# Plain fp32 products in the preparation, queries turned tile by tile inside attention, and weight loads two in flight

### What is the reference?

```python
q = (layernorm(x) @ Wq + bq) * scale
k, v = split(cond @ Wkv + bkv)            # 16 heads of 16
q, k = fq_sym(q, axis=-1), fq_sym(k, axis=-1)
v = fq_sym(v, axis=tokens)
attn = fq_unsigned(softmax(einsum('bhqd,bhkd->bhqk', q, k)))
x = x + tanh(g) * (einsum('bhqk,bhkd->bhqd', attn, v) @ Wp + bp)
x = x + tanh(g2) * moe(layernorm(x))      # scatter by expert, gate, up, down, gather
```

### Which lines change?

The preparation multiplies fp32 operands directly: the high and low halves, the tiles that held them and the instructions that made them are gone, and one product stands where there were three. All rows of the keys are turned before attention as before, but of the queries only the first tile is (two groups of eight heads). The other seven tiles' rows are turned in fourteen pieces of eight transposes inside attention, at the steps in `TURN_AT`, each copied out by VectorE one step later; `q_rows` therefore lives on through attention. The addition of the projection's bias to x moves from the preparation into attention's steps 4, 8, 12 and 16. The shared experts' weights are loaded at step 76. The nine weight pieces behind the last scores wait for the piece before the last one, on two semaphores in turn.

```diff
-            actT_hi = sb("actT_hi", [P, KD, T], F32R, prep)
-            actT_lo = sb("actT_lo", [P, KD, T], F32R, prep)
...
-        def mm3(pe, out, l_hi, l_lo, r_hi, r_lo, start=True, stop=True, **kw):
-
-            pe.matmul(out, l_hi, r_hi, start=start, stop=False, **kw)
-            pe.matmul(out, l_hi, r_lo, start=False, stop=False, **kw)
-            return pe.matmul(out, l_lo, r_hi, start=False, stop=stop, **kw)
...
-        FIRST_ACT, FIRST_DVE = 9, 12
-        STACK_ON_ACT = [i < FIRST_ACT or i >= FIRST_DVE and i % 5 in (0, 2) for i in range(2 * HEADS0)]
+        STACKS = HEADS0 + 2
+        STACK_ON_ACT = [i not in (8, 9, 10, 13, 14, 16) for i in range(STACKS)]
...
+        def q_turned(t, hh):
+
+            return qstack[:, t // TH, hh * 8:(hh + 1) * 8, t % TH * P:(t % TH + 1) * P]
+
         def stack_out(copy, i):
-            ps, h = bank16(4 + i % 4, BF16), i % HEADS0
+            ps = bank16(4 + i % 4, BF16)
             if i < HEADS0:
-                return copy(kstack[:, h, :], ps)
-            return copy(qstack[:, :, h, :], ps.rearrange("p (f n) -> p f n", f=2))
+                return copy(kstack[:, i, :], ps)
+            return copy(q_turned(0, i - HEADS0), ps.rearrange("p (h n) -> p h n", h=8))
+
+        def q_tile_turned(pe, ps, t, hh):
+
+            for i in range(8):
+                last = pe.transpose(ps[:, i * P:(i + 1) * P],
+                                    q_rows[:, t * HEADS0 + hh * 8 + i, :, :].rearrange("p r d -> p (r d)"), identb[:, :])
+            return last
...
-                pool.wait_ge(c1["wkv_hi"], 1)
-                pool.tensor_tensor(wkv_lo[:, :, :], wkv_raw, wkv_hi[:, :, :].bitcast(F32),
-                                   ALU.subtract).then_inc(c1["wkv_lo"], 1)
...
-                pool.tensor_tensor(x[:, :, :], x[:, :, :], bp_b[:, :].unsqueeze(1).to_broadcast([P, NT, D]), ALU.add)
...
-                act.activation(wkv_hi[:, :, :], wkv_raw, ACT.Copy).then_inc(c1["wkv_hi"], 1)
-                act.wait_ge(ld["ctxT"], 32)
-                for k in range(KD):
-                    act.activation(actT_hi[:, k, :], ctxT[:, k, :], ACT.Copy).then_inc(c1["ctx_hi"], 1)
-                act.wait_ge(ld["wq"], 16)
-                act.activation(wq_hi[:, :, :], wq_raw, ACT.Copy).then_inc(c1["wq_hi"], 1)
...
-                for k in range(KD):
-                    dve.wait_ge(c1["ctx_hi"], k + 1)
-                    dve.tensor_tensor(actT_lo[:, k, :], ctxT[:, k, :], actT_hi[:, k, :].bitcast(F32),
-                                      ALU.subtract).then_inc(c1["ctx_lo"], 1)
...
-                for k in range(KD):
-                    for n in range(NH):
-                        u = k * NH + n
-                        dve.wait_ge(c1["x_hi"], u + 1)
-                        cut = slice(n * BANK, (n + 1) * BANK)
-                        dve.tensor_tensor(actT_lo[:, k, cut], bank(4 + u), actT_hi[:, k, cut].bitcast(F32),
-                                          ALU.subtract).then_inc(c1["x_lo"], 1)
...
                 quantize(HD0 ** -0.5)
-
-                stacks(0, FIRST_ACT + 2)
-                rest(q_rows, (1, 2), 2)
-                stacks(FIRST_ACT + 2, FIRST_DVE)
-                lowest(q_rows, 3, (4, 5), 6, 2)
-                dve.wait_ge(c1["low"], 2)
-                repeat(q_rows, (7,), 6).then_inc(c1["rows"], 1)
-                stacks(FIRST_DVE, HEADS0)
-
+                stacks(0, 11)
+                rest(q_rows, 2)
                 for c in range(KD):
                     dve.wait_ge(c1["vt_ps"], c + 1)
                     dve.tensor_copy(v16[:, :, c * P:(c + 1) * P],
                                     bank16(2 + c, BF16).rearrange("p (t n) -> p t n", t=NT)).then_inc(c1["v16"], 1)
-                stacks(HEADS0, 2 * HEADS0)
+                stacks(11, 15)
+                dve.tensor_scalar(out_scale[:, :], sv[:, :], 1.0 / PMAX, None, ALU.mult)
+                lowest(q_rows, 3, 6, 2)
+                first, others = slice(0, HEADS0), slice(HEADS0, NT * HEADS0)
+                repeat(q_rows, (1, 2), 0, first)
+                repeat(q_rows, (4, 5), 3, first)
+                dve.wait_ge(c1["low"], 2)
+                repeat(q_rows, (7,), 6, first).then_inc(c1["rows"], 1)
+                repeat(q_rows, (1, 2), 0, others)
+                stacks(15, STACKS)
+                repeat(q_rows, (4, 5), 3, others)
+                repeat(q_rows, (7,), 6, others)
...
-                def project_tokens(w_hi, w_lo, ps, banks, sb_):
+                def project_tokens(act_T, w, ps, banks, sb_, turned=None):
 
                     for u in range(NT // 2):
                         if u >= banks:
                             pe.wait_ge(sb_, u - banks + 1)
+                        if turned is not None and u % 2 == 0:
+                            pe.wait_ge(turned, KD * (u // 2 + 1))
                         for j in range(2):
                             tt = slice((2 * u + j) * P, (2 * u + j + 1) * P)
                             for k in range(KD):
-                                last = mm3(pe, bank(u % banks)[:, j * D:(j + 1) * D], actT_hi[:, k, tt],
-                                           actT_lo[:, k, tt], w_hi[:, k, 0:D], w_lo[:, k, 0:D],
-                                           start=k == 0, stop=k == KD - 1)
+                                last = pe.matmul(bank(u % banks)[:, j * D:(j + 1) * D], act_T[:, k, tt], w[:, k, 0:D],
+                                                 start=k == 0, stop=k == KD - 1)
                         last.then_inc(ps, 1)
...
-                pe.wait_ge(c1["rows"], 3)
-                for i in range(HEADS0, 2 * HEADS0):
+                pe.wait_ge(c1["rows"], 2)
+                for i in range(HEADS0, STACKS):
                     stack(i)
...
+        TURN_AT = (2, 6, 10, 14, 18, 22, 26, 30, 34, 36, 62, 64, 66, 68)
...
-                shared_in(0)
                 loaded = 0
                 for s in range(STEPS):
                     turn(s)
+                    if s == TURN_AT[-1] + 8:
+                        sp.wait_ge(c2["q_ps"], len(TURN_AT))
+                        shared_in(0)
                     if s in (70, 86):
                         sp.wait_ge(c2["scores"], STEPS // 2)
-                        tiles_in(0, 16 + (s - 70) // 4, 4, cw["gu0"])
+                        tiles_in(0, 16 + (s - 70) // 4, 4, gu0[loaded % 2])
                         loaded += 1
                 sp.wait_ge(c2["scores"], STEPS)
                 for first in (0, 4, 8, 12, 24, 28, 32, 36, 40):
                     if first == 32:
                         sp.wait_ge(c2["out_ps"], STEPS)
-                    sp.wait_ge(cw["gu0"], 16 * loaded)
-                    tiles_in(0, first, 4, cw["gu0"])
+                    sp.wait_ge(gu0[loaded % 2], 16 * (loaded // 2))
+                    tiles_in(0, first, 4, gu0[loaded % 2])
                     loaded += 1
...
+                    if t and head % 8 == 0:
+                        pe.wait_ge(c2["q"], 2 * t - 1 + head // 8)
...
+                def q_transposed(j):
+
+                    pe.wait_ge(c2["q"], j)
+                    if TURN_AT[j] > 4 * HEADS0 - 4:
+                        pe.wait_ge(cp["ranked"], 1)
+                    q_tile_turned(pe, bank16(1, BF16), 1 + j // 2, j % 2).then_inc(c2["q_ps"], 1)
...
+                    if s in TURN_AT:
+                        q_transposed(TURN_AT.index(s))
...
+                def q_out(j):
+
+                    dve.wait_ge(c2["q_ps"], j + 1)
+                    dve.tensor_copy(q_turned(1 + j // 2, j % 2),
+                                    bank16(1, BF16).rearrange("p (h n) -> p h n", h=8)).then_inc(c2["q"], 1)
+
                 for s in range(STEPS):
                     row_max(s)
+                    if s - 1 in TURN_AT:
+                        q_out(TURN_AT.index(s - 1))
...
+                    if s in (4, 8, 12, 16):
+                        two = x[:, UNIT[s // 4 - 1], :]
+                        pool.tensor_tensor(two, two, bp_b[:, :].unsqueeze(1).to_broadcast([P, 2, D]),
+                                           ALU.add).then_inc(cp["bp"], 1)
```

More of the change, by code:

```diff
@@ L13 @@
 F32 = mybir.dt.float32
-F32R = mybir.dt.float32r
 F16 = mybir.dt.float16
@@ L103, in build @@
         ctxT = sb("ctxT", [P, KD, T])
-        with ExitStack() as prep:
-            actT_hi = sb("actT_hi", [P, KD, T], F32R, prep)
-            actT_lo = sb("actT_lo", [P, KD, T], F32R, prep)
         xT = sb("xT", [P, KD, T])
@@ L205, in build @@
         with ExitStack() as prep:
[L206 to L209, removed]
             bq_b = sb("bq_b", [P, D], F32, prep)
@@ L214, in build @@
             tok2 = sb("tok2", [P, NT, D], F32, prep)
-            q_rows = sb("q_rows", [P, NT * HEADS0, PAIRS, HD0], BF16, prep)
             amax = sb("amax", [P, NT * HEADS0], F32, prep)
@@ L224, in build @@
         pT = sb("pT", [P, PT_RING, NT, P], F16, attention0)
+        q_rows = sb("q_rows", [P, NT * HEADS0, PAIRS, HD0], BF16, attention0)
         attention0.close()
```

(135 more changed lines are left out.)

4 lines of the change are left out of this document (removed).

### What does the profiler show before the change?

The page is one execution under the profiler, slowest core; times in us unless marked ns, Lnnn a source line. Parts: engine busy times, 40 slices in busy tenths (PEclk is TensorE's granted clock), DMA queues, the critical chain, the costliest instruction groups (busy, mean ns, idle before and its releaser), DMA issues.

```text
span 927.2 us, 20304 instructions
## 1 busy us (share of the span) xinstructions
PE 741.1 (80%) x5759; PEld 546.4 (59%) x5759; DVE 540.2 (58%) x1325; ACT 447.7 (48%) x1065; POOL 480.0 (52%) x524
## 2 busy tenths in 40 slices
PE   4637787787878588799999999973778577999974
PEld 4634445454445466577777777752556466887863
DVE  5997886977868364344444444427785543544435
ACT  4445777676666411244444444432665214666650
POOL 4342766588788854043343333336516673565650
PEclk9867777765565589799999999995798798999997
DMA  8903997999999977566665666637902835665638
GB/s 272 381 3 87 178 170 141 159 186 209 211 185 189 226 235 256 181 201 191 198 196 183 195 194 189 190 106 297 348 2 100 222 142 163 187 192 182 199 109 317
DMA packets 221973, 175.53 MB, mean 189 GB/s; under 512 B 146586, under 2 KB 200810, under 8 KB 220842
## 3 DMA queue, kind: packets, MB, share of 16 engines
q1 hardware_dynamic: 207866, 132.52, 56.5%
q0 software_dynamic: 13728, 41.17, 12.2%
q10 hardware_dynamic: 272, 0.52, 0.2%
HBM read 87.92 MB, written 52.69 MB: 152 GB/s over the span
## 4 chain that ended last, share of the span: by engine, by line
PE 32%; DMA 16%; POOL 15%; DVE 10%; issue 10%; ACT 5%; SPq 2%; POOLq 0%; DVEq 0%; ACTq 0%
PE psum L985 12%; PE psum L1018 9%; POOL y_dram L1695 7%; DMA pT<-p 6%; DMA W<-in_wffn 6%; ACT e L1156 4%; POOL p L1672 3%; POOL xs_dram L1685 3%; DVE nmax L1300 3%; PE psum L952 2%; PE psum L997 2%; DMA W<-y_dram 2%; PE psum L856 1%; DMA y_dram<-ybuf,idxi 1%; DVE stats L264 1%
## 5 line engine op out<-in xcount | busy, mean ns | idle before, releaser
L1695 POOL DMA_INDIRECT y_dram<-ybuf,idxi x174 | 167.4, 962 | 228.9 <-ACT ybuf L1205 203.7
L1479 DVE COPY hT<-psum 88x256 f32<-88x256 f32 (+2 forms) x214 | 74.2, 347 | 205.9 <-PE psum L997 203.6
L985 PE MATMUL psum<-W,xTs 128*128 x696 | 193.6, 401 | 0.0
L1300 DVE TENSOR_REDUCE nmax<-psum 128x1 f32<-128x1024 f32 x128 | 153.8, 1221 | 41.9 <-PE psum L856 25.2
L1156 ACT ACTIVATE e<-psum,nmax 128x1024 f32<-128x1024 f32 x128 | 142.5, 1114 | 65.8 <-POOL p L1672 44.0
L1672 POOL TENSOR_SCALAR p<-e 128x1024 f16<-128x1024 f32 x128 | 133.6, 1043 | 70.3 <-ACT e L1156 43.8
L856 PE MATMUL psum<-kstack,qstack 128*128 128x512 bf16 x256 | 113.2, 540 | 30.1 <-ACT e L1156 28.3
L1205 ACT ACTIVATE ybuf<-psum,dot 128x256 f32<-128x256 f32 x174 | 82.4, 473 | 111.0 <-PE psum L1018 110.9
L1685 POOL DMA_INDIRECT xs_dram<-xaug,posi x112 | 109.9, 982 | 37.3 <-issue 32.8
L985 PEld LDWEIGHTS psum<-W,xTs 128*128 128x128 f32 x696 | 114.7, 191 | 20.5 <-issue 0.5
L1195 ACT ACTIVATE sg<-psum 128x176 f32<-128x176 f32 (+2 forms) x214 | 60.9, 285 | 130.7 <-PE psum L985 65.2
(11 more groups left out here) (241 smaller groups left out, 1165.7 us busy)
## 6 DMA issues: line engine op xcount, KB each, us to landing
xs<-xs_dram SPq DMA_DIRECT2D x174, 160.0 KB, 2.7
W<-in_wffn SPq DMA_DIRECT2D x17, 1024.0 KB, 8.1
xs_dram<-zeros SPq DMA_DIRECT2D x2, 5120.0 KB, 26.7
oT<-in_wffn SPq DMA_DIRECT2D x96, 88.0 KB
osb_v<-in_wffn SPq DMA_DIRECT2D x94, 88.0 KB
W<-y_dram SPq DMA_DIRECT2D x6, 1024.0 KB, 6.7
W<-y_dram SPq DMA_DIRECT2D x8, 768.0 KB, 9.1
W<-in_wffn SPq DMA_DIRECT2D x4, 768.0 KB
```

Source lines behind the costliest of these rows:

```text
L985: last = pe.matmul(out, xTs[:, n % 2, k, :], Wv[layer][:, k, :, :, bass.DynSlice(of_block[q][0], 1), :], start=k == 0, stop=k == KD - 1)
L1300: dve.tensor_reduce(nmax[:, s % S_RING:s % S_RING + 1], bank(s_bank(s), 2), AX.X, ALU.max, negate=True).then_inc(c2["max"], 1)
L1695: pool.indirect_dma_start(y_dram[layer][:, :], bass.IndirectOffsetOnAxis(idxi[:, slot:slot + 1], 0), ybuf[:, b % Y_RING, :], None).then_in ...
```

### How long did it take before?

| | before |
|---|---|
| median of 3 runs | 932.03 us (929.45 to 934.66) |
| profiled execution, its own time | 928.97 us |
| profiled execution, span | 927.2 us |
| granted TensorE clock, mean | 0.838 |
| busy: TensorE, VectorE, ScalarE, GpSimd | 80%, 58%, 48%, 52% |
| chain that ended last: TensorE, transfers, GpSimd, VectorE, issue, ScalarE | 32%, 16%, 15%, 10%, 10%, 5% |

### Did it help?

Run time stayed within half a per cent, up by 0.49%.

The changed kernel takes 934.91 us (median of 26 runs) against 930.37 us for the kernel before (26 runs beside it). The ratio is 1.0049, with a 95% interval of 1.0034 to 1.0064: slower by half a per cent. The forecast was 923 us, range 909 to 938, with 0.62 on faster. The time lies inside the range and on the wrong side.

A forecast was written before the change was run, and what follows sets the result against it. VectorE was taken to pace the preparation, turns to hold its maxima in attention, and weight loads and scatters to bound the stretch behind: 932 - 14 (preparation) + 10 (turns) - 5 (loads) = 923 us, range 909 to 938.

The forecast's parts named there:

- The preparation ends 14 us earlier: Preparation, paced by VectorE: attention's first scores, at 82.8 us before, would start some 14 us earlier (4 + 3 + 1 + 6).
- 8 and 6: Preparation: 4 + 3 + 1 us for wait, subtractions and moved output scale; 6 us for about nine of VectorE's ten copies leaving.
- 4 for a wait: Preparation: VectorE's 8.9 us wait for ScalarE's high half goes; put at 4 us, since loads explain only about half.
- 3 for the two subtractions that go: Preparation: VectorE's two subtractions making low halves (3.3 and 2.5 us) go; counted as 3 us in the sum.
- 1 for a moved instruction: Preparation: the output scale is moved, counted as 1 us won.
- The turns cost attention 10 us: Attention: fourteen turns each hold VectorE's next maximum by scores, transposes and copy, less slack; 10 us given back.
- the forecast's discount: Attention: slack taken off a turn's 0.6 + 0.7 + 0.7 us, leaving 1 us per early turn and little per late one.
- the 1 us charged: Attention: cost the forecast put on each of the ten early turns, after slack.
- The late turns cost little: Attention: the four late turns were charged little, against 1 us for each early turn.
- Two weight pieces in flight bring 5 us: Weight loads behind attention: two in flight gain 8 us or more, only about 5 counting because the next step awaits scatters.
- The strongest way to the other side: Attention: each turn stalls VectorE its full 2 us without slack, 28 us lost, giving 941 us; slower had chance 0.18.
- 19 won: Whole kernel: gains set against 28 us of stalls, with 14 us from the preparation and 5 from the weight loads.
- The clock: TensorE's granted clock, 0.838 in the mean before, could add to either side; no size or chance of its own.

### Why was the prediction wrong?

A turn is eight transposes of query rows on TensorE and one copy of their result on VectorE; the change moved fourteen turns from the preparation into attention. The main cause: the copies stand on VectorE ahead of the next row maximum and each waits 2.04 us there (28.6 us over 14) for transposes that TensorE issues behind a later step's scores. Attention, from its first exp to its last, went from 225.3 to 250.1 us. Moving only the copies, by two row maxima, brought it to 228.1 us and the kernel to 912.5 us; turning all queries ahead of attention brought it to 226.2 us and the kernel to 919.8 us.

Point by point:

- **The preparation ends 14 us earlier: near in the sum (12.5 us), by luck in the terms.** First scores at 70.3 us instead of 82.8 us. With all queries turned there, and the rest of the change kept, they came at 79.8 us, so dropping the halves and rearranging the work gave 3.0 us, and the fourteen turns moved out gave 9.5 us, where the forecast had put 8 and 6: two errors that nearly cancel. Its 8 were 4 for a wait, 3 for the two subtractions that go (5.8 us of work; why only 3 of it counted was not said) and 1 for a moved instruction. The 4 us of earlier start were given back by the products. TensorE starts on the keys at 7.8 us instead of 12.4 us, but VectorE can quantize them from 19.57 us instead of 20.42 us, since the sixteen fp32 products kept TensorE busy for 9.5 us, with 1.6 us of waiting for VectorE between them, up to their last copy-out at 18.84 us, where the 48 fp32r ones had needed 7.3 us (12.39 to 19.69 us). VectorE's collisions with GpSimd, told in the last section, cost it about 6.0 us here and about 5.4 us in the old kernel, so they took little of the gain.
- **The turns cost attention 10 us: the step that failed.** The mechanism was the right one: a copy between two maxima that waits for scores and transposes. Its size was not. The forecast summed 0.6 us for scores, 0.7 us for transposes and 0.7 us for the copy, and then took half of it off as slack, for the ten early turns, and nearly all of it for the four late ones. At the clock granted there (0.69 on average) scores took 1.01 us in a turn read from the trace, and the transposes 1.06 us in ten of the fourteen, so that the wait alone was 2.04 us and with the copy a turn held VectorE for 2.7 us. The forecast's 0.6 and 0.7 us are close to what scores and transposes take at the higher of the two levels (0.61 us each), and the old kernel had been granted 0.72 in these steps. Against a variant without turns in attention, the loss was 23.9 us, 1.7 us a turn: 14.9 us over steps 0 to 36, with nine turns (67.6 - 52.7), 4.3 us over steps 60 to 72, with the four late ones (25.0 - 20.7), and the rest between and behind. Of the 2.7 us only 1.0 us a turn was caught up, where the forecast's discount had been half of the sum or more.
- **The reason why slack was overestimated.** Four steps took 5.8 us before, on average over the first 36, and cannot take less than about 5.2 us, four times an exp and its read-out (1.11 + 0.19 us). So the early turns, four steps apart, leave 0.6 us to catch up in. The changed kernel shows periods of 7.0 to 8.1 us with one turn in each. The bound is rough: it would leave a loss of 2.1 us a turn, and 1.7 us was measured. But it could have been summed from the old profile, and it would have put the early turns far above the 1 us charged.
- **The late turns cost little: wrong.** They are two steps apart, and lost 1.1 us each. Steps are slower there: twelve took 20.7 us without turns against at least 15.6 us for the exps, which by the same bound leaves 1.3 us to catch up in for each of the four.
- **Two weight pieces in flight bring 5 us: right in kind, 6 to 7 us in size.** With the pieces one at a time again, and all else changed, the first routed block came 60.5 us after the last exp, not 54.1 us, and the kernel took 944.1 us. The forecast had counted only 5 us because the next step also waits for the scatters, and the chain that ended last bears that out: the last scatter's data landed at 373.3 us, and the first routed block follows at 376.8 us. Against the old kernel the whole stretch is 10.4 us shorter by one of its profiles (64.5 us) and 8.1 us by another (62.2 us); what made the 2 to 4 us beyond the loads was not looked for.
- **The strongest way to the other side was the one that happened.** It said 2 us a turn with no slack, 28 us lost against 19 won, 941 us. The loss was 24 us, and 21 to 23 us were won. A slower kernel was given a chance of 0.18, on the strength of a discount for which no row had been read.

What the sum should have been, with the measured terms: 12.5 us won ahead of attention, 25.2 us lost inside, 8 to 10 us won behind. That is 2 to 5 us slower, and 4.5 us is what the medians show. With the copies one row maximum later attention took 230.7 us, and two later 228.1 us: at one maximum of delay only 7.9 us of the 28.6 us of waits were left, so the second had little to win. What stays open: why TensorE was granted a higher clock with the copies late. The clock is no rival for the cause of the loss, since attention without turns took 226.2 us at an even lower one (0.67 against 0.69 over steps 0 to 36), but with stalls it does set the length of the transposes that a copy waits for; how much of the 24 us that is was not separated.

### What carries over to other kernels?

When work is woven into a loop that several engines share, look at where each engine meets it in its own order, not at what it costs. An instruction that waits for something issued later in the loop than its neighbour's input blocks the neighbour; consume it a few steps later and it is nearly free, as here, where moving the copies by two steps was worth 22 us and left 1.9 us of cost. And a loop's slack is its period less the busiest engine's work in it: sum it before counting on it to absorb a stall.

### What did the runs show of the hardware?

- **VectorE's order is kept even when the next instruction is ready.** In the changed kernel a row maximum whose scores were ready at 113.76 us started at 116.54 us, behind a copy that waited. The Trainium skill says the same in "PSUM — Partial Sum Buffer", section "Engine vs sequencer instructions": ScalarE's, VectorE's and GpSimd's queues are strict first in, first out. By that rule, the trace agrees.
- **TensorE's clock differed with the order of another engine's work, and set the length of a wait.** With the copies early the granted clock was 0.69 over steps 0 to 36, with the same work and late copies 0.86. The eight transposes of a turn took 1.06 us in most turns of the one and 0.61 us in most of the other, as the clock stands at its level of 1.2 or of 2.4 GHz. That the stalls lowered the clock is not shown: without any turns or copies in attention it was 0.72 in the old kernel and 0.67 in the variant that turned all queries ahead, as low as with the stalls.
- **One fp32 product cost TensorE more than three fp32r products of the same shape.** The groups of TensorE from 0 to 30 us, changed kernel first (a product is two records there: 32 for sixteen), then the old one:

```profile
L525 PE MATMUL psum<-kstack,ctxT 128*128 128x256 f32 x32 | 9.5, 461 | 9.3 <-DMA ctxT<-in_ctxT 7.8 <-DVE tok L433 1.6
```

```profile
L256 PE MATMUL psum<-wkv_hi,actT_hi 128*128 128x256 f32 x16 | 5.3, 334 | 12.4 <-DVE actT_lo L443 12.4
L257 PE MATMUL psum<-wkv_lo,actT_hi 128*128 128x256 f32 x16 | 5.0, 314 | 0.0
L258 PE MATMUL psum<-wkv_hi,actT_lo 128*128 128x256 f32 x16 | 5.0, 313 | 0.0
```

The busy times of the three old groups overlap; all of them ran within 7.3 us. Both kernels ran their first products at about half the pace of the later ones. At the faster pace the fp32 records started 0.22 us apart, two to a product, and the fp32r ones 0.12 us apart, three to a product: 0.43 us against 0.35 us. Dropping the halves saved the work of making them, not time on TensorE.
- **A copy on VectorE took nine times as long beside GpSimd.** In the changed kernel's preparation (VectorE's timeline, then GpSimd's):

```profile
33.74 0.67 DVE L453 COPY qstack<-qstack 128x2048 bf16<-128x2048 bf16 x1
...
38.56 5.87 DVE L453 COPY qstack<-qstack 128x2048 bf16<-128x2048 bf16 x1
44.46 2.48 DVE L433 TENSOR_TENSOR tok<-psum,bq_b 128x512 f32<-128x512 f32 x4
```

```profile
36.59 7.29 POOL L351 TENSOR_SCALAR qstack<-qstack 128x2048 bf16<-128x2048 f32 x1
```

A copy of this shape took 0.69 us in the old kernel with GpSimd idle (at 36.70 us), 0.67 us here where it started 0.2 us ahead of a GpSimd instruction, and 5.87 us while GpSimd's instruction ran from 36.59 to 43.88 us; it ends 0.55 us behind that. GpSimd seems to have been held too: this instruction started while a VectorE operation with two inputs ran (35.52 to 38.64 us), and took 7.29 us where the old kernel's took 5.39 us. The old kernel shows it too: a VectorE instruction on 128x128 values took 4.03 us, from 49.59 us, beside a GpSimd addition that ran from 49.04 to 53.54 us; its like in the changed kernel took 0.23 us. The Trainium skill, "SBUF — State Buffer", section "SBUF: two separate sides", calls the port pair of the two engines an exclusive lock that blocks the loser for the whole instruction; it says so of certain VectorE forms, not of all. The trace agrees: the copy ends just behind GpSimd's, not at a shared rate, and a VectorE reduction of 2.29 us in the middle of the old kernel's 5.39 us GpSimd instruction (at 44.99 us) took no longer than its like at 20.42 us, for nearly all of which GpSimd was idle. The copy lost 5.2 us on the engine that sets the pace of the preparation, and with the operation before it (3.12 us instead of 2.29) about 6.0 us; the old kernel lost about 5.4 us at four smaller instructions, each compared with its like in the other kernel. No run took the collisions away.
